# Chunks of 24 steps instead of 32 in a fused recurrent and mixture kernel

## The edit

Chunks have 24 steps behind a first one of 16: 11 chunks, of 64 and ten times 96 tokens. The six groups of the convolution are cut anew; the last holds one chunk of 96 tokens where it held 128 + 64. Gates are applied by a table of their own, with eight hidden buffers instead of six, and all chunks take four gate operations a slot. The outputs go in eight blocks, seven over the head and one for the last group.

```diff
-CHUNK_STEPS, EDGE_STEPS = P // B, 16
+CHUNK_STEPS, EDGE_STEPS = 24, 16
...
-HIDS, SPLITS = 6, 6
+HIDS, SPLITS = 8, 6
...
-FIRST_HIGH_AFTER, HIGH_AFTER, LOW_AFTER = 6, 3, 4
+HIGH_AFTER, LOW_AFTER = 3, 4
 LATE_HIGH_AFTER, LATE_LOW_AFTER = 4, 6
+GATES_AFTER, LATE_GATES_AFTER = 11, 9
...
+OUT_BLOCKS = 8
...
+GATED_AT = [max(at + 2, CHUNK_AT[n // UNITS] + (GATES_AFTER if n // UNITS < CHUNKS - 1 else LATE_GATES_AFTER)) for n, at in enumerate(HIDDEN_AT)]
+EVEN_AT = [at + 2 if n % UNITS < SHARED_UNITS else GATED_AT[n] for n, at in enumerate(HIDDEN_AT)]
+HIGH_AT = [min(at + (HIGH_AFTER if n < LATE_UNIT else LATE_HIGH_AFTER) - 2, OUTPUT_AT[n] - 2) for n, at in enumerate(EVEN_AT)]
+LOW_AT = [min(at + (LOW_AFTER if n < LATE_UNIT else LATE_LOW_AFTER) - 2, OUTPUT_AT[n] - 1) for n, at in enumerate(EVEN_AT)]
...
-GROUPS = [(0, 2), (2, 4), (4, 5), (5, 6), (6, 7), (7, 9)]
+GROUPS = [(0, 3), (3, 5), (5, 7), (7, 9), (9, 10), (10, 11)]
...
-    each = 2 if c < CHUNKS - 2 else 4
+    each = 4
...
-                late = sum(336 if n < UNITS * (CHUNKS - 1) else 187 for _, n, _ in moe_at(g)) or 600
+                late = sum(255 for _, n, _ in moe_at(g)) or 600
...
-                busy += 335 * (g in X3_AT) + 170 * any(2 <= g - at - 1 <= GATE_OPS // 2 + 1 for at in CHUNK_AT)
+                busy += 335 * (g in X3_AT) + 640 * any(2 <= g - at - 1 <= GATE_OPS // 4 + 1 for at in CHUNK_AT)
...
-        COPIED = range(1, CHUNKS, 2)
+        CUTS = [round(j * HEAD.stop / (OUT_BLOCKS - 1)) // B * B for j in range(OUT_BLOCKS)] + [TOKENS]
+        out_block = lambda c: slice(CUTS[c], CUTS[c + 1])
+        out_size = lambda c: CUTS[c + 1] - CUTS[c]
+        COPIED = (1, 3, 5)
...
-        STORED = [(0, 3), (3, 5), (5, 7), (7, CHUNKS)]
+        STORED = [(0, 2), (2, 4), (4, 6), (6, OUT_BLOCKS)]
...
-                if c < GROUPS[LAST_GROUP][0]:
+                if c < OUT_BLOCKS - 1:
                     pe.wait_ge(head_read, 1)
...
-                for n in units_at(HIDDEN_AT, g - 2):
+                for n in units_at(GATED_AT, g):
                     if not is_shared(n):
```

More of the change, by code:

```diff
@@ L162 @@
 OUTPUT_AT = [slot_of("output", n) for n in range(CHUNKS * UNITS)]
-HIGH_AT = [at + (FIRST_HIGH_AFTER if SHARED_UNITS <= n < UNITS else HIGH_AFTER if n < LATE_UNIT else LATE_HIGH_AFTER) for n, at in enumerate(HIDDEN_AT)]
-LOW_AT = [min(at + (FIRST_HIGH_AFTER + 1 if SHARED_UNITS <= n < UNITS else LOW_AFTER if n < LATE_UNIT else LATE_LOW_AFTER), OUTPUT_AT[n] - 1) for n, at in enumerate(HIDDEN_AT)]
+GATED_AT = [max(at + 2, CHUNK_AT[n // UNITS] + (GATES_AFTER if n // UNITS < CHUNKS - 1 else LATE_GATES_AFTER)) for n, at in enumerate(HIDDEN_AT)]
+EVEN_AT = [at + 2 if n % UNITS < SHARED_UNITS else GATED_AT[n] for n, at in enumerate(HIDDEN_AT)]
+HIGH_AT = [min(at + (HIGH_AFTER if n < LATE_UNIT else LATE_HIGH_AFTER) - 2, OUTPUT_AT[n] - 2) for n, at in enumerate(EVEN_AT)]
+LOW_AT = [min(at + (LOW_AFTER if n < LATE_UNIT else LATE_LOW_AFTER) - 2, OUTPUT_AT[n] - 1) for n, at in enumerate(EVEN_AT)]
+assert all(a < b for a, b in zip(HIDDEN_AT, HIGH_AT)) and all(a <= b < c for a, b, c in zip(HIGH_AT, LOW_AT, OUTPUT_AT))
 X3_AT = [OUTPUT_AT[UNITS * c + UNITS - 1] for c in range(CHUNKS)]
-GROUPS = [(0, 2), (2, 4), (4, 5), (5, 6), (6, 7), (7, 9)]
+GROUPS = [(0, 3), (3, 5), (5, 7), (7, 9), (9, 10), (10, 11)]
 LAST_GROUP = len(GROUPS) - 1
@@ L386, in build @@
         ps_last = view(hid_bank[0], 2 * P)
-        out_banks = [view(b, P) for b in (*rnn_bank, spike_bank, y_bank, *hid_bank[1:], dve_bank)]
+        out_banks = [view(b, 2 * P) for b in (*rnn_bank, spike_bank, y_bank, *hid_bank[1:], dve_bank)]
         logs_loaded, wx_loaded, wh_loaded = sem("logs_loaded"), sem("wx_loaded"), sem("wh_loaded")
@@ L511, in _ @@
                     wait_out(sp, c)
-                at = slice(chunk(first).start, chunk(end - 1).stop)
+                at = slice(CUTS[first], CUTS[end])
                 sp.dma_start(out_t[:, :, at], stream[:, :, in_stream(at)]).then_inc(out_stored, 16)
@@ L660, in residual @@
                 for mt in range(KD):
-                    products(out_banks[c % len(out_banks)][:, mt, 0:CHUNK_TOKENS[c]], [(identity, stream[:, mt, in_stream(chunk(c))])], first=mt == 0)
+                    products(out_banks[c % len(out_banks)][:, mt, 0:out_size(c)], [(identity, stream[:, mt, in_stream(out_block(c))])], first=mt == 0)
             def outputs(c):
-                if c < GROUPS[LAST_GROUP][0]:
+                if c < OUT_BLOCKS - 1:
                     pe.wait_ge(head_read, 1)
@@ L670, in outputs @@
                 for mt in range(KD):
-                    last = products(out_banks[c % len(out_banks)][:, mt, 0:CHUNK_TOKENS[c]], [(w_out_dt[:, mt * P:(mt + 1) * P], y_t[:, chunk(c)])], first=mt == 0 and c not in COPIED)
+                    last = products(out_banks[c % len(out_banks)][:, mt, 0:out_size(c)], [(w_out_dt[:, mt * P:(mt + 1) * P], y_t[:, out_block(c)])], first=mt == 0 and c not in COPIED)
                 last.then_inc(out_sums, 1)
@@ L714, in _ @@
             project(LAST_GROUP)
-            for c in range(CHUNKS):
+            for c in range(OUT_BLOCKS):
                 if c in COPIED:
@@ L829, in copy_out @@
                 for kd in range(KD):
-                    nc.scalar.activation(stream[:, kd, in_stream(chunk(c))], out_banks[c % len(out_banks)][:, kd, 0:CHUNK_TOKENS[c]], ACT.Identity, bias=out_bias[:, kd:kd + 1]).then_inc(out_copied, 1)
+                    nc.scalar.activation(stream[:, kd, in_stream(out_block(c))], out_banks[c % len(out_banks)][:, kd, 0:out_size(c)], ACT.Identity, bias=out_bias[:, kd:kd + 1]).then_inc(out_copied, 1)
             z_copies(LAST_GROUP)
@@ L981, in add_out @@
                 for kd in range(KD):
-                    at = stream[:, kd, in_stream(chunk(c))]
-                    nc.vector.scalar_tensor_tensor(at, out_banks[c % len(out_banks)][:, kd, 0:CHUNK_TOKENS[c]], out_bias[:, kd:kd + 1], at, ALU.add, ALU.add).then_inc(out_done, 1)
+                    at = stream[:, kd, in_stream(out_block(c))]
+                    nc.vector.scalar_tensor_tensor(at, out_banks[c % len(out_banks)][:, kd, 0:out_size(c)], out_bias[:, kd:kd + 1], at, ALU.add, ALU.add).then_inc(out_done, 1)
             for g in range(SLOTS):
@@ L1074, in _ @@
             nc.vector.tensor_tensor(by_time(y_t, LAST), by_time(c_t, LAST), turned(state, LAST), ALU.mult).then_inc(last_read, 1)
-            for c in range(6, CHUNKS):
+            for c in range(6, OUT_BLOCKS):
                 if c not in COPIED:
```

## The computation

```python
x = x + rnn(x, cond, Wx, Wh)          # h' = tanh(x_t Wx' + h Wh'), 256 steps
x = x + spikes(x, W, V, alpha, cond)  # u = a(u - s) + (1-a)(x_t W' + s V); s = u > 1
x = x + moe(x, cond, ...)             # 2 shared experts (silu), 8 routed (gelu), top 2
# last: a convolution of 32 taps, a projection, a linear scan, a product
conv = conv_b + sum(x_pad[:, k:k + L] * cond[k] for k in range(32))
B, C = split(conv @ Wp + bp); B = softplus(B); C = tanh(C)
state = decay * state + dt * B * (x @ Ws + bs)       # scan over 256 steps
x = x + (C * state) @ Wo + bo
```

## Baseline

| what | us |
|---|---|
| median of 3 runs | 391.77 (391.51 to 394.12) |
| the profiled execution | 393.34, span 391.5 |
| TensorE matmul busy | 353.6 (90%) |
| VectorE busy | 307.4 (78%) |
| ScalarE, GpSimd busy | 229.7 each (59%) |
| VectorE busy in 340 to 350 us | 9.74 of 10.00 |
| GpSimd busy in 340 to 350 us | 10.00 of 10.00 |

### Profiler output for the unedited kernel

The page is one execution under the profiler, slowest core; times in us unless marked ns, Lnnn a source line. Parts: engine busy times, 40 slices in busy tenths (PEclk is TensorE's granted clock), DMA queues, the critical chain, the costliest instruction groups (busy, mean ns, idle before and its releaser), DMA issues.

```text
span 391.5 us, 22267 instructions; the slowest of 8 cores (386.7 to 391.5 us)
## 1 busy us (share of the span) xinstructions
PE 353.6 (90%) x8918; PEld 336.8 (86%) x8918; DVE 307.4 (78%) x1713; ACT 229.7 (59%) x1247; POOL 229.7 (59%) x441
## 2 busy tenths in 40 slices
PE   1679978999799999999999989899999998979896
PEld 1568877999799999999999888789899997979795
DVE  2578698668356799986578799999788989998874
ACT  4457566546466465547655765566665573776805
POOL 0877658722452258448743687569544875896750
PEclk9999999999899999999999999999999999998899
DMA  7985400000200010011002000020002000110003
GB/s 182 310 282 170 120 4 30 6 4 21 40 5 3 19 44 5 4 22 40 3 5 54 7 5 4 4 56 7 2 6 57 4 4 4 56 30 3 3 2 107
DMA packets 6871, 16.99 MB, mean 43 GB/s; under 512 B 1776, under 2 KB 3056, under 8 KB 6768
## 3 DMA queue, kind: packets, MB, share of 16 engines
q1 hardware_dynamic: 6768, 15.57, 14.0%
HBM read 14.49 MB, written 1.08 MB: 40 GB/s over the span
## 4 chain that ended last, share of the span: by engine, by line
PE 64%; DVE 20%; issue 6%; POOL 3%; ACT 3%; DMA 2%; SPq 1%; DVEq 0%; POOLq 0%; ACTq 0%
PE rnn_bank L523 19%; PE hid_bank L523 18%; PE spike_bank L523 12%; PE y_bank L523 12%; DVE hid_lo L1047 4%; DVE dve_bank L967 3%; PE hid_bank L635 2%; DVE dve_bank L993 2%; DMA small<-small_w 2%; DVE w_split L1018 2%; DVE minus_kept L1005 1%; DVE h_split L1002 1%; DVE spikes L996 1%; DVE conv L967 1%; DVE act_g L1027 1%
## 5 line engine op out<-in xcount | busy, mean ns | idle before, releaser
L523 PE MATMUL rnn_bank<-h_split,wh_split 128*128 128x40 f16 (+3 forms) x3060 | 133.9, 182 | 20.8 <-DVE h_split L1002 11.4
L523 PEld LDWEIGHTS rnn_bank<-h_split,wh_split 128*128 128x128 f16 x3060 | 110.9, 98 | 31.8 <-DVE h_split L1002 15.2
L523 PE MATMUL hid_bank<-stream_split,w_split 128*128 128x128 f16 (+1 forms) x1728 | 119.8, 214 | 2.6 <-DVE act_g L1027 2.5
L766 ACT ACTIVATE h_split<-rnn_bank 128x8 f16<-128x8 f32 x255 | 45.4, 178 | 123.1 <-PE rnn_bank L523 121.6
L523 PEld LDWEIGHTS hid_bank<-stream_split,w_split 128*128 128x128 f16 x1728 | 92.9, 98 | 2.8 <-DVE act_g L1027 2.6
L523 PE MATMUL spike_bank<-spikes,v_split 128*128 128x40 f16 (+3 forms) x2040 | 91.8, 180 | 1.5 <-DVE spikes L996 1.4
L523 PE MATMUL y_bank<-hid_hi,w_split 128*128 128x128 f16 (+1 forms) x864 | 91.3, 215 | 1.5 <-DVE hid_lo L1047 0.8
L993 DVE TENSOR_TENSOR dve_bank<-spike_bank,minus_kept 128x8 f32<-128x8 f32 x256 | 43.6, 170 | 53.1 <-PE spike_bank L523 50.8
L1162 POOL TENSOR_TENSOR hid<-hid,gates_all 128x256 f32<-128x256 f32 (+1 forms) x72 | 59.4, 827 | 39.5 <-DMA gates_all<-gates_scratch 20.0
L1173 POOL TENSOR_TENSOR tap_sum<-tap_sum,tap_product 128x128 f32<-128x128 f32 (+2 forms) x114 | 65.3, 584 | 26.0 <-ACT tap_product L817 25.8
L523 PE MATMUL y_bank<-hid_lo,w_split 128*128 128x128 f16 (+1 forms) x432 | 75.2, 215 | 0.0
(11 more groups left out here) (145 smaller groups left out, 483.2 us busy)
## 6 DMA issues: line engine op xcount, KB each, us to landing
rows<-big_w SPq DMA_DIRECT2D x14, 512.0 KB, 7.1
gates_all<-gates_scratch SPq DMA_DIRECT2D x7, 512.0 KB, 4.8
stream<-x_t SPq DMA_DIRECT2D x1, 896.0 KB, 12.8
small<-small_w SPq DMA_DIRECT2D x1, 772.0 KB, 7.4
small<-small_w SPq DMA_DIRECT2D x1, 571.0 KB, 9.9
gates_all<-gates_scratch SPq DMA_DIRECT2D x2, 256.0 KB, 3.7
out_t<-stream SPq DMA_DIRECT2D x2, 256.0 KB, 2.5
out_t<-stream SPq DMA_DIRECT2D x1, 320.0 KB, 2.8
```

The source lines that it names most:

```text
L523: last = nc.tensor.matmul(out, w, v, start=first and j == 0, stop=j == len(pairs) - 1, skip_group_check=True)
L766: nc.scalar.activation(h_split[0][:, :, step(g + 1)], at, ACT.Tanh, scale=1.0 / W_SCALE).then_inc(h_hi_done, 1)
```

## Timing with the edit

The edit cost 7.2% of the run time.

The changed kernel takes 420.99 us (median) beside 392.63 us for the kernel before on the same chip: 1.0724 times as long (95% interval 1.0669 to 1.0779). One of its four runs took 430.93 us with the cores of one die at a lower clock, and the ratio leaves it out. The profiled execution spans 418.7 us.

What follows compares the result with a forecast made beforehand. TensorE was taken to bound the kernel until about 337 us, VectorE as much behind that. VectorE's work reaches 370 us, plus 10 to the scan, 2 for it, 5 for 22 taps and 10 for the close: 397 us, range 384 to 404.

Steps and rivals of the forecast that it cites:

- Groups of taps come late, and the scan's wait for them decides: Behind the recurrences: 23 old taps of 0.33 us left, 42 of chunk 9, only twelve of 0.23 us covering the scan's wait.
- The long scan starts at 380 us, by a sum of VectorE's work: From 340 us: old taps 7.5 us, splits and gates 13, chunk 9's taps 9.7, giving 370; then 10 to the scan.
- The scan and 22 taps behind it, 7 us: Behind the wait for the head: 2 us for the long scan and 5 us for the 22 taps after it.
- The closing stage gets shorter by 2.5 us, to 10: At the kernel's end: the closing stage handles half the columns, saving perhaps 2.5 us and leaving 10 us.
- The folded product halves, 4 us less: Last group's folded product: 96 columns instead of 192, about half of 9.10 us left; 4 us counted on the faster side.
- Three us of mixture move into the recurrences and five leave the tail: Mixture behind the recurrences falls by some 5 us; about 3 us of that work move into the recurrences.
- The faster way: Old taps fit before the recurrences' end, chunk 9's hide under the last mixture: 384 us; faster by over 1%, chance 0.30.

## Afterwards

### Why the direction was right and the time wrong

The forecast was slower, 397 us with a range of 384 to 404; it is 421.0 us.

**The main cause.** The long scan of the head starts 21.2 us behind the last mixture instead of 6.1, because the head's last group of taps, chunk 9 by itself, ends 9.1 us behind that mixture where the head's taps used to end 7.8 us ahead of it. From the last tap some 12 us pass to the scan (merge, projection, copies, table load, softplus, two GpSimd products), and VectorE stands for 9.3 us of them. That the grouping is enough was shown without the new chunks: the kernel before with only the last chunk in a last group of its own, the chunk before it made the head's last group, and chunks 4 and 5 put together, took 420.6 us beside 393.3 us (ratio 1.0701), the whole loss; 3.9 us of it is a later end of the recurrences. It isn't the only way there: chunks of 24 with the last two in the last group still took 416.3 us, with the head's last tap 1.5 us behind the last mixture. So of the 16.9 us by which that tap moved, 7.6 go back with the grouping, and 9.3 stay with the shorter chunks and what was changed with them. The stages behind the last mixture lose 22.8 of the 28.2 us between the spans (medians over the cores): 15.1 to the scan, 3.2 in the taps behind it, 4.5 in the close.

**Groups of taps come late, and the scan's wait for them decides: right.** The forecast named the wait, its place and its cause. With the scan moved behind 20 more taps of the last group, VectorE's stand fell from 9.3 to 4.8 us and the time to 417.6 us.

**The long scan starts at 380 us, by a sum of VectorE's work: this step failed; it started at 395.3 on the profiled core.** Three terms of the sum were too small. The recurrences were to end at 340 us and ended at 347. From there to chunk 9's last tap the forecast added up 30 us of VectorE's work, as if done without a gap, and it took 36: VectorE was busy for 32.9 us of them (23.7 of the 27 under the last mixture and all of the 9.2 behind it), so about half of the miss is more work and half is waiting under the mixture. The path to the scan was put at 10 us and took 12.1.

**The scan and 22 taps behind it, 7 us: right** (2.1 and 4.9 us on that core).

**The closing stage gets shorter by 2.5 us, to 10: this step failed too; it took 16.4 us.** The step counted columns and took the clock of before, and the outputs of all 1024 tokens stand in this stage in both kernels. TensorE, starved for 8.0 and 6.7 us ahead of this stage, had 0.50 of its clock in all of it, the lower level of 1.2 GHz, on all eight cores; in the kernel before it had 1.00 up to its last matmul. In the kernel with the scan 20 taps later the clock fell within this stage, and four matmuls of one shape took 0.71 us ahead of the fall and 1.25 us behind it. The eight output blocks by themselves, on the kernel before, left the time at 392.6 us and the close at 11.6 us, so it isn't the blocks. That the waits lowered the clock is read from the order in the traces; no run kept TensorE busy through them. The Trainium skill, page "TensorE: Matmul & The Clock Gate", section "Loop structure matters more than you think", shows a loop in which a long wait for DMA ahead of each matmul drops the clock to half; the trace agrees with that fall, though the waits here were for VectorE and GpSimd, with 0.73 and 0.74 granted on average in the two stretches of waiting and 0.50 behind the second.

Together the late scan (15.3 us) and the longer close (6.4) make 21.7 of the 24.0 us between 397 and 421.0. The other 2.3 lie between the trace's span (418.7), in whose time the sum was made, and the measured time.

**The folded product halves, 4 us less: too much.** On 96 columns it took 7.25 us instead of 9.10, with 0.69 of the clock; with full clock, in the changed kernel with fewer taps, it took 5.12. It ended before the long scan started, so it isn't in the sum above.

**Three us of mixture move into the recurrences and five leave the tail: the second about right, the first too small.** The last mixture became 6.3 us shorter (33.5 to 27.2), but the recurrences end 10.4 us later. The grouping alone, with chunks of 32, made them end 3.9 us later. How much of the rest is the fixed work of two more chunks was not isolated.

**The faster way**, old taps done ahead of the recurrences' end, did not come: of the group of chunks 7 and 8, 27 taps on 192 columns were left behind 347 us, where 23 had been forecast. Taking most of the taps of the head's last two groups out brought the changed kernel to 406.9 us and no further, as the head's merge then stood behind GpSimd's gates of the last mixture and its projection behind TensorE's part of it, and the close still had half the clock. What else the chunk length costs, in the recurrences and in the 26 tap operations that need the last chunk itself (10 before), was not measured by itself.

### What to carry to other kernels

When work is regrouped, look at which group feeds a step that is done once for many (here a scan over all but the last group), and follow its last input to that step through every engine: the path of 12 us has to start that much ahead, whatever the sums of busy time say. Price the stage behind a new wait at the clock that the wait leaves, not at the one of before.

### What the runs showed of the hardware that was not expected

TensorE's clock, once down in the second wait, did not come back in the closing stage, though TensorE was busy for 12.87 of its 16.40 us; the same kind of work in the kernel before, behind a full stage (9.47 of 9.80 us busy), had 1.00 of it up to the last matmul. Behind the first wait the clock did come back, during the folded product: TensorE was busy there for 9.96 of 12.10 us, and 0.64 was granted on average. With the grouping alone, the folded product on 64 columns ran for 9.62 us without a pause, and the clock stayed at 0.50 through it and to the end. And with the scan 20 taps later, the clock came back and fell again in the close, though none of TensorE's waits in between was longer than 1.57 us on the profiled core (it was busy for 1.07 of the last 3.80 us ahead of the outputs). Why some stretches brought the clock back and others didn't stays open.
